# An attention-pooling kernel whose first eight tiles are loaded by two engines' queues

**Trace summary.** The page is one execution under the profiler, slowest core; times in us unless marked ns, Lnnn a source line. Parts: engine busy times, 40 slices in busy tenths (PEclk is TensorE's granted clock), DMA queues, the critical chain, the costliest instruction groups (busy, mean ns, idle before and its releaser), DMA issues.

```text
span 139.8 us, 6290 instructions
## 1 busy us (share of the span) xinstructions
PE 66.8 (48%) x1704; PEld 56.5 (40%) x1704; DVE 123.2 (88%) x1133; ACT 106.3 (76%) x674; POOL 120.3 (86%) x116
## 2 busy tenths in 40 slices
PE   3050003833565743434567644434458544485970
PEld 2020003632445633333447444433337444484840
DVE  1569898988989899989989899989899999999832
ACT  2276677884878798798878787998878898978460
POOL 7257659978899999999999999999999999998942
PEclk9999999999985799999975899999965999999999
DMA  4999999999999999999999999999999999993002
GB/s 99 444 425 428 434 423 414 423 440 414 421 426 423 423 418 432 422 420 425 428 425 425 436 425 421 421 436 425 421 413 417 422 417 414 407 410 121 5 5 75
DMA packets 6806, 52.87 MB, mean 378 GB/s; under 512 B 773, under 2 KB 1416, under 8 KB 3592
## 3 DMA queue, kind: packets, MB, share of 16 engines
q1 hardware_dynamic: 6336, 52.50, 90.1%
q10 hardware_dynamic: 456, 0.20, 0.5%
HBM read 52.43 MB, written 0.26 MB: 377 GB/s over the span
## 4 chain that ended last, share of the span: by engine, by line
DMA 51%; DVE 19%; issue 9%; POOL 7%; PE 6%; SPq 3%; ACT 3%; DVEq 1%; POOLq 0%; ACTq 0%
DMA x_slots<-r_padded_embeddings_dram 51%; DVE dve_prods L607 16%; PE partial_ps L506 5%; POOL pool_prods L322 5%; SPq L268 3%; POOL weights L331 2%; ACT pool_prods L385 2%; DVEq L607 1%; ACT probs L394 1%; DVE turned L631 1%; DVE neg_batch_max L636 0%; DVE neg_max L642 0%; PE raw_ps L526 0%; DVE seg_max L625 0%; ACT partial L420 0%
## 5 line engine op out<-in xcount | busy, mean ns | idle before, releaser
L607 DVE SCALAR_TENSOR_TENSOR dve_prods<-x_slots,vec_ps 128x128 f32<-128x128 f32 x516 | 114.0, 282 | 7.7 <-DMA x_slots<-r_padded_embeddings_dram 7.3
L385 ACT ACTIVATE pool_prods<-pool_prods 128x128 f32<-128x128 f32 x284 | 83.8, 297 | 24.2 <-POOL pool_prods L322 23.1
L322 POOL TENSOR_TENSOR pool_prods<-x_slots,w_rep 128x640 f32<-128x640 f32 (+2 forms) x64 | 88.3, 1401 | 13.4 <-DMA x_slots<-r_padded_embeddings_dram 13.3
L506 PE MATMUL partial_ps<-x_slots,weights 128*32 128x128 f32 x1600 | 62.2, 296 | 61.1 <-POOL weights L331 61.1
L506 PEld LDWEIGHTS partial_ps<-x_slots,weights 128*32 128x32 f32 x1600 | 51.5, 119 | 69.6 <-POOL weights L331 66.6
L385 ACT ACTIVATION_READ_ACCUMULATOR pool_prods<-pool_prods 128x1 f32 x284 | 53.2, 187 | 0.0
L607 DVE DVE_READ_ACCUMULATOR dve_prods<-x_slots,vec_ps 128x1 f32 x516 | 43.2, 84 | 0.0
L331 POOL TENSOR_TENSOR weights<-probs,sel 128x400 f32<-128x400 f32 x31 | 27.0, 871 | 0.5 <-ACT probs L394 0.5
L394 ACT ACTIVATE probs<-masked,neg_max 128x25 f32<-128x25 f32 x32 | 9.7, 304 | 1.5 <-DVE neg_max L642 1.4
L526 PE MATMUL raw_ps<-partial,fold 128*32 128x128 f32 x32 | 6.9, 302 | 0.7 <-ACT partial L420 0.7
L394 ACT ACTIVATION_READ_ACCUMULATOR probs<-masked,neg_max 128x1 f32 x32 | 6.0, 187 | 0.0
(11 more groups left out here) (54 smaller groups left out, 29.4 us busy)
## 6 DMA issues: line engine op xcount, KB each, us to landing
x_slots<-r_padded_embeddings_dram SPq DMA_DIRECT2D x25, 1600.0 KB, 13.5
x_slots<-r_padded_embeddings_dram SPq DMA_DIRECT2D x4, 832.0 KB, 13.2
x_slots<-r_padded_embeddings_dram SPq DMA_DIRECT2D x4, 768.0 KB, 11.6
x_slots<-r_padded_embeddings_dram SPq DMA_DIRECT2D x5, 512.0 KB, 11.3
x_slots<-r_padded_embeddings_dram SPq DMA_DIRECT2D x3, 576.0 KB, 12.0
x_slots<-r_padded_embeddings_dram SPq DMA_DIRECT2D x1, 320.0 KB, 13.2
x_slots<-r_padded_embeddings_dram SPq DMA_DIRECT2D x1, 192.0 KB, 13.3
out_dram<-result ACTq DMA_DIRECT2D x1, 192.0 KB, 2.1
```

The costliest lines, as they stand in the source:

```text
L322: pool.tensor_tensor(pool_prods[:, i % 2, lo - first:hi - first, :], xs[i % SLOTS][:, lo:hi, :], w_rep[:, :].unsqueeze(1).to_broadcast([P, ...
L385: done = act.activation(prods, prods, ACT.Copy, accum_out=scores[:, i % BUFS, j:j + 1])
L506: done = pe.matmul(into[PB * q:PB * (q + 1), 0:D], weights[:, b, j, :], xs[i % SLOTS][:, j, :], start=(m < GROUPS), stop=(m >= 2 * ROWS - ...
L607: done = dve.scalar_tensor_tensor(dve_prods[:, h, n, :], row_of(k, m, j), 1.0, w_ps, ALU.mult, ALU.mult, accum_out=scores[:, b, j:j + 1])
```

**Starting point.**

- time, median of 3: 141.88 us
- the profiled execution: 141.59 us, its span 139.8 us
- VectorE busy: 123.2 us (88%)
- GpSimd busy: 120.3 us (86%)
- ScalarE busy: 106.3 us (76%)
- TensorE busy (matmul): 66.8 us (48%)
- HBM read: 52.43 MB, 377 GB/s over the span
- DMA queue of the sync engine: 52.50 MB, 90.1% of 16 engines
- chain that ended last: DMA of x 51%, VectorE 19%, issue 9%, GpSimd 7%, TensorE 6%

**Reference program.**

```python
scores = jnp.einsum('bld,d->bl', x, w_att) + b_att[0]
scores = jnp.where(jnp.arange(L)[None, :] < lengths[:, None], scores, -jnp.inf)
attn = jax.nn.softmax(scores, axis=-1)
pooled = jnp.einsum('bld,bl->bd', x, attn)
mu, var = jnp.mean(pooled, axis=-1, keepdims=True), jnp.var(pooled, axis=-1, keepdims=True)
out = (pooled - mu) * jax.lax.rsqrt(var + 1e-05) * ln_gamma + ln_beta
```

**Change tried.** Of the first eight tiles, 3, 5 and 7 are no longer issued by the sync engine. ScalarE issues them, each in one transfer, behind its five small loads and ahead of the copy of `w_rep`. All later loads stay where they are.

```diff
     CREDITED = (6, 7)
+
+    SCALAR_LOADS = (3, 5, 7)
...
             for i in range(SLOTS):
-                load(0, i)
+                if i not in SCALAR_LOADS:
+                    load(0, i)
...
             act.dma_start(rows_in[:, 3 * D:3 * D + 1], row_vector(b_att)).then_inc(rest_landed, 16)
+            for i in SCALAR_LOADS:
+                act.dma_start(xs[i][:, :, :].rearrange("p j d -> p (j d)"), x_tiles[i, :, :]).then_inc(x_landed[i], 16)
             act.wait_ge(w_ps_ready, 1)
             act.copy(w_rep[:, :], z_ps[:, 0:D]).then_inc(w_rep_ready, 1)
```

**After the run.** Run time went up by 2.2%.

With the change the kernel takes 145.36 us (median of four runs, 144.33 to 146.66) where it took 141.91 us (four runs, 141.78 to 141.96). The ratio is 1.022, with a 95% interval of 1.0154 to 1.0286: slower, though the interval leaves open whether by more than 2%. One disturbed run, 146.66 us, is left out of the ratio and not of the median. The profiled execution took 145.81 us with a span of 144.1 us, 4.3 us more than the span before.

The account below looks back on a forecast made before the run. The stream of x was taken to bound the kernel to about 101 us, then VectorE. Tile 2 at 24.4 us plus 22 x 3.64 gives 104.5 us against 101.13, so +3.4 us on 141.9: 145.3 us, range 142.4 to 147.2.

Parts of the forecast that it names:

- Its first half: Start of the x stream: tiles 1 and 2 come late, tile 2 at 24.4 us (between 22.5 and 25.7).
- the step that carried the loss to the end: VectorE, tiles 2 to 23: already full at 3.64 us a tile, it keeps a delay of 3.4 us at tile 24.
- Two queues share the engines by halves, so the tiles needed first come late.: DMA engines, first eight tiles: each queue at half rate until ScalarE's three tiles are in; tile 2 arrives at 24.4 us.
- Two queues or ScalarE's issuing cost nothing by themselves; the order does.: Loads of the first eight tiles: only arrival order changes; the rival, two queues or ScalarE's issuing costing time, got no chance.
- VectorE works from tile 2 to tile 23 without a pause, and the 3.4 us it is behind at tile 24 stay.: VectorE: 24.4 + 22 x 3.64 = 104.5 us where tile 24 was begun at 101.13 us; the full rest shifts +3.4 us.
- the forecast's 3.64: VectorE's time per tile in us, from maxima for pairs of tiles 7.37, 7.28 and 7.17 us apart.
- Slots come free later, but nothing is to be counted for that.: Ring of x: first slot free some 9 us later, but tile 8 needed only at about 46 us, so nothing counted.
- The sum: VectorE from tile 2 at 24.4 us, plus 22 x 3.64, reaches tile 24 at 104.5 us: +3.4 us.
- The two wrong steps: VectorE's 3.4 us delay lasts to the end; the slots that come free some 9 us later count for nothing.

**Why the number was right and its main step wrong.**

The forecast was 145.3 us and the time is 145.36 us. Its first half, that the first tiles come late, held; the step that carried the loss to the end did not, so the close number is luck. The main cause is a gap in the stream of x: the slots of tiles 8 and 9 come free 6.7 and 9.1 us late, the DMA rate falls as low as 196 GB/s between 33 and 41 us, and no later stage wins that time back.

- **Two queues share the engines by halves, so the tiles needed first come late.** Right. Between 15 and 20 us each queue had 49.3% of the engines, and tile 2 began at 23.39 us where 24.4 us was forecast and 15.18 us was measured before.
- **Two queues or ScalarE's issuing cost nothing by themselves; the order does.** Right as far as it is measured. With four tiles on ScalarE's queue (1, 3, 5, 7), which arrive nearly in the order of use, the kernel takes 141.88 us, ratio 0.9999 (0.9975 to 1.0023). With the order of the change on the sync engine's queue alone it takes 144.1 us, ratio 1.0153 (1.0106 to 1.02). The Trainium skill, "DMA: Bandwidth & Descriptors", in "Rules for kernel authors", says that spreading loads over issuing engines brings no bandwidth, because they share the same DMA engines; the trace agrees, with 421 GB/s from two queues between 15 and 20 us against 430 GB/s from one between 15 and 22.3 us.
- **VectorE works from tile 2 to tile 23 without a pause, and the 3.4 us it is behind at tile 24 stay.** Wrong. VectorE and GpSimd had caught up with the stream at tile 14 (67 us); from there to tile 24 GpSimd waits for each load again, and between 80 and 90 us VectorE is busy 9.47 of 10 us. From tile 5 on a tile took them 3.57 us and not the forecast's 3.64, which was the mean of three intervals of two tiles; the last of them alone, 7.17 us, gave 3.59. From tile 4, begun at 30.95 us, 20 tiles at that pace would reach tile 24 at 102.4 us, 1.2 us late; it was begun 4.3 us late, just after its load. With a ninth slot, which keeps the stream whole, and with the loops written out to make it possible, the change (147.06 us) is as fast as the loads in order (147.09 us), though it begins tile 4 at 30.96 us and not at 23.30.
- **Slots come free later, but nothing is to be counted for that.** Wrong, and this is the main cause. The sum saw that the first slot comes free just when the queue of x runs dry, but looked at when tile 8 is needed for arithmetic (46 us) and not at when the stream needs its slot. The bytes of the first eight tiles are moved by about 33 us; tile 8 was issued at 33.14 us instead of 26.48, and tile 9 at 37.98 instead of 28.88. From 33 to 41 us the rate is 196, 371, 354 and 230 GB/s in steps of 2 us, where it was 410 to 443 GB/s. Nothing that the stream loses is won back, as it sets the pace up to tile 24: with the arithmetic on time up to tile 7 and only the issue of tiles 8 to 10 held back, until 39.17 us for tile 8, the kernel took 148.8 us, 7.0 us more.

All seven changed kernels that keep their loops bear this out. Each load has 16 arrival times in the trace, as many as there are DMA engines. The table has the delay of the first and of the last of them for tile 24, against 98.98 and 101.03 us before, and by how much the same profiled execution is longer than the 141.59 us of the kernel before:

| kernel | first part late, us | last part late, us | execution longer, us |
|---|---|---|---|
| the change | 2.61 | 4.27 | 4.22 |
| its order of the first tiles, one queue | 2.34 | 2.62 | 2.67 |
| tiles 1, 3, 5 and 7 on ScalarE's queue | -0.13 | 0.67 | 0.64 |
| one queue, tile 4 issued behind 5 and 7 | 2.25 | 2.88 | 2.94 |
| loads of tiles 8 to 10 held back | 7.35 | 7.51 | 7.57 |
| the change, two weight spreads earlier | 3.05 | 3.38 | 3.37 |
| its order on one queue, two spreads earlier | 1.92 | 3.11 | 3.11 |

The delay of the last part is the delay of the kernel, within 0.06 us each time, so a backlog of the arithmetic that lasts to tile 24 has nothing left to explain. Where the two middle columns differ, part of the load has fallen further behind than the stream as a whole.

The two wrong steps offset each other: a backlog of 3.4 us that is in fact won back stood in for a delay of the stream of 4.3 us in the profiled run, 3.5 us in the median. The sum would have failed on a kernel with more slots.

What stays open: of the 4.3 us, 2.6 are the gap in the DMA rate, and the other 1.7 us are the last part of each load, which trails the first by 3.71 us where it trailed by 2.05. Why it trails further is not shown. Nor is it settled whether the second queue has to do with it: with one queue and the same order the last part trails by 2.33 us, and this makes up the difference between the two profiled executions (145.81 and 144.26 us), but the intervals of the two kernels' times overlap. On the kernel's own loops no run has tiles as late as this without a gap; there the backlog alone is estimated at up to 1.2 us, by the pace above. The written-out kernel lost only 0.5 us to the gap (147.55 us with eight slots), on a ground that is 5.4 us slower for another reason.

**What to carry to other kernels.**

Where a stream through a ring of buffers sets the pace, as here up to tile 24, a late first buffer has two prices, and they must be counted apart: the arithmetic may catch up, but time that the stream has lost is not won back (none of it was here). Find the moment at which the loads already issued run out (here 33 us) and see for each later load whether its buffer is free before that; the distance (here about 33 - 26.5 = 6.5 us, less the start of a transfer) is all the lateness that the consumers may have. When loads are spread over queues, share them so that they still arrive in the order of use: two queues with every second tile cost nothing, and the same queues with 0, 1, 2, 4, 6 and 3, 5, 7 cost 2.2%.

**What the runs showed of the hardware that was not expected.**

- Landings trail the bytes. In the kernel whose loads of tiles 8 to 10 were held back, the DMA rate of the first eight tiles ends near 33 us (275 GB/s in the window from 32 to 34 us, 26 in the next), yet tile 7 was first used at 35.86 us. Its 16 parts arrived between 33.6 and 35.8 us. A gap in the stream begins some 2 to 3 us before the consumers can see it.
- Writing all loops out, with the same work, nine slots and fewer counted instructions (5572 instead of 6290), took 147.09 us where the kernel with its loops took 141.62 us in the same comparison. The two instruction queues carried 13 and 16 packets instead of 7 and 7. Every third or fourth tile came 4.8 us after the last and not 3.84 (GpSimd's starts at 88.60, 93.41 and 97.24 us).
- The slow tiles are a matter of one part in 16. In the written-out kernel with its loads in order the last part of a tile arrives 0.8 us after the first for tile 2 and 8.1 us after it near 120 us, while the last but one trails by 3.6 us. It falls back in steps of about 1 us, and seven of the ten 16 KB packets of instructions between 30 and 121 us coincide with such a step. So the instruction packets probably slow one DMA engine, and each tile waits for it; the packets do not name their engine, so this is argued, not shown.
